# Residual sums and the skip term of a selective scan: from TensorE matmuls to VectorE, with the steps and the filler matmuls set anew

### What is the reference?

```python
h = rmsnorm(x, w_norm1)
z = (h @ W_in.T) * sigmoid(h @ W_gate.T)                    # 384 channels
dt_in, Bm, Cm = split(z @ W_xproj.T)                        # 96, 16, 16
dt = softplus(dt_in @ W_dt.T + b_dt)
h[t] = exp(dt * A) * h[t - 1] + (dt * z) * Bm               # 384 channels x 16 states
y = sum_over_states(h * Cm) + D_skip * z                    # the skip term
x = residual + y @ W_out.T                                  # first residual sum
hf = rmsnorm(x, w_ffn_norm)
out = x + (silu(hf @ W_gate_ffn.T) * (hf @ W_up.T)) @ W_down.T
```

### What was edited?

The D times z term was a matmul with a diagonal matrix that opened each sum over states; it becomes part of the VectorE instruction that takes the sum out of PSUM, in place of a ScalarE copy. The two residual sums were matmuls with the identity that opened the output and down projections; they become additions on VectorE, reading PSUM, in place of ScalarE copies. Many jobs move to other pairs. The unit table changes, and units by which a pair exceeds its budget are carried to the next pairs and lower their fillers. The routing of the third chunk moves behind the first half of the last chunk's exit.

```diff
-        enter_at = {..., 1: [("egate", 0)], 4: [("egate", 1)], 5: [("egate", 2)], 6: [("ez", 0)],
+        enter_at = {..., 1: [("egate", 0)], 2: [("egate", 1)], 5: [("egate", 2)], 6: [("ez", 0)],
...
-        leave_at = {2: [("lout", 0)], 3: [("lout", 1)], 9: [("lturn", 0), ("lturn", 1)], 10: [("lgate", 0)], 11: [("lgate", 1)],
-                    12: [("lup", 0)], 14: [("lup", 1)], 16: [("lgate", 2)], 17: [("lgate", 3)], 19: [("lup", 2)], 20: [("lup", 3)],
+        leave_at = {3: [("lout", 0)], 4: [("lout", 1)], 10: [("lturn", 0), ("lturn", 1)], 11: [("lgate", 0)], 12: [("lgate", 1)],
+                    14: [("lup", 0)], 16: [("lup", 1)], 18: [("lgate", 2)], 19: [("lgate", 3)], 20: [("lup", 2)], 21: [("lup", 3)],
                     22: [("ldown", 0)], 23: [("ldown", 1)]}
-        leave_late = {5: [("lnext", 0), ("lnext", 1)], 6: [("lrout", 0)], 7: [("lrout", 1)], 8: [("lscore", 0)]}
+        leave_late = {6: [("lnext", 0), ("lnext", 1)], 8: [("lrout", 0)], 9: [("lrout", 1)], 10: [("lscore", 0)]}
...
# GpSimd: add_mamba
-                    if c and n in (5, 6):
-                        add_mamba(c - 1, n - 5)
+                    if c and n in (11, 12):
+                        add_mamba(c - 1, n - 11)
...
# ScalarE: leave_out, leave_down and take_y go
...
# TensorE: leave_out, leave_down
-                                      [(ident, x_rows[:, c * CT + 2 * x + j, :])] + [(yT[:, g, t], wout[:, g, :]) for g in range(DG)])
+                                      [(yT[:, g, t], wout[:, g, :]) for g in range(DG)])
...
-                                      [(ident, h_rows[:, c * CT + 2 * x + j, :])] + [(actT0[:, f, t], wdown[:, f, :]) for f in range(FF0)])
+                                      [(actT0[:, f, t], wdown[:, f, :]) for f in range(FF0)])
...
# TensorE: sum_states
-                    pe.matmul(ps[:, Y_BANK, :], diag_d[:, g, :], zT[c % 2][:, g, :], start=True, stop=False)
...
-                                     hc[(2 * q + r // 2) % 4][:, (r % 2) * CN:(r % 2 + 1) * CN], start=False, stop=(i == 3))
+                                     hc[(2 * q + r // 2) % 4][:, (r % 2) * CN:(r % 2 + 1) * CN], start=(i == 0), stop=(i == 3))
...
-            cost = dict(eturn=1, egate=4, ez=4, elow=6, edt=2, ebc=2, lout=6, lturn=1, lgate=4, lup=4, ldown=8, lnext=1, lrout=4,
-                        lscore=1, rank=1)
+            cost = dict(eturn=1, egate=4, ez=4, elow=6, edt=2, ebc=2, lout=4, lturn=1, lgate=4, lup=4, ldown=6, lnext=1, lrout=4,
+                        lscore=4, rank=1)
...
+            def spare_units():
+
+                behind, spare = 0, {}
+                for c in range(NCH):
+                    for n in range(PAIRS):
+                        room = 7 - 2 - (2 if n % 2 else 0) - sum(cost[job[0]] for job in work_at(c, n)) - behind
+                        spare[c, n], behind = max(room, 0), max(-room, 0)
+                return spare
...
# TensorE: keep_busy
-                units = 7 - 2 - (2 if n % 2 else 0) - sum(cost[job[0]] for job in todo)
+                units = spare[c, n]
...
# VectorE
+            def take_y(c, g):
+
+                ve.wait_ge(s_sum, 12 * c + 4 * g + 4)
+                ve.scalar_tensor_tensor(out=yT[:, g, :], in0=zT[c % 2][:, g, :], scalar=col[:, V_DSK + g:V_DSK + g + 1], in1=ps[:, Y_BANK, :],
+                                        op0=ALU.mult, op1=ALU.add).then_inc(s_yfree, 1)
+                ve.drain().then_inc(s_yT, 1)
+
+            def leave_rows(c, x):
+
+                bank, n = seats["lout", c, x]
+                rows, mine = slice(c * CT + 2 * x, c * CT + 2 * x + 2), slice(2 * x, 2 * x + 2)
+                ve.wait_ge(s_wfull[bank], n + 1)
+                ve.tensor_tensor(mr[:, mine, :], ps[:, bank, 0:2 * D].rearrange("p (j d) -> p j d", j=2), x_rows[:, rows, :], ALU.add)\
+                  .then_inc(s_wfree[bank], 1)
+                ve.drain().then_inc(s_mr, 1)
+                stats(mr, 2 * x)
+
+            def leave_sums(c, x):
+
+                bank, n = seats["ldown", c, x]
+                rows = slice(c * CT + 2 * x, c * CT + 2 * x + 2)
+                ve.wait_ge(s_hm, 2 * (c + 1))
+                ve.wait_ge(s_wfull[bank], n + 1)
+                ve.tensor_tensor(h_rows[:, rows, :], ps[:, bank, 0:2 * D].rearrange("p (j d) -> p j d", j=2), h_rows[:, rows, :], ALU.add)\
+                  .then_inc(s_wfree[bank], 1)
+                ve.drain()
+                stats(h_rows[:, c * CT:(c + 1) * CT, :], 2 * x)
...
# VectorE: tile_moments
+                if c and n == 2:
+                    take_y(c - 1, 2)
+                if n in (10, 18):
+                    take_y(c, (n - 10) // 8)
+                if 0 < c < NCH - 1 and n == 23:
+                    leave_sums(c - 1, 0)
+                if c >= 2 and n == 1:
+                    leave_sums(c - 2, 1)
+                    join(mvn)
+                if c and n in (4, 5):
+                    leave_rows(c - 1, n - 4)
+                    if n == 5:
                         join(mvl)
...
# VectorE, behind the scan
-            ve.wait_ge(s_ch, LAST)
-            route_picks(0, E0, 2 * CT, CT)
+            take_y(NCH - 1, 2)
             half_rows(0)
             half_xT(0)
-            route_places(0, E0, 2, 2 * CT, CT, 6)
...
             half_act(0, 3)
+            ve.wait_ge(s_ch, LAST)
+            route_picks(0, E0, 2 * CT, CT)
             half_act(1, 0)
             half_act(1, 1)
+            route_places(0, E0, 2, 2 * CT, CT, 3)
```

More of the change, by code:

```diff
@@ L224, in tower @@
         s_rr, s_hm, s_hf, s_fT, s_sl, s_act = [sem(n) for n in ("s_rr", "s_hm", "s_hf", "s_fT", "s_sl", "s_act")]
-        s_up, s_mr, s_hx, s_ln, s_raws, s_sc0 = [sem(n) for n in ("s_up", "s_mr", "s_hx", "s_ln", "s_raws", "s_sc0")]
+        s_up, s_mr, s_ln, s_raws, s_sc0 = [sem(n) for n in ("s_up", "s_mr", "s_ln", "s_raws", "s_sc0")]
         s_xn, s_rT, s_hr, s_ch = [sem(n) for n in ("s_xn", "s_rT", "s_hr", "s_ch")]
@@ L260, in place @@
             return c, g, m // 2, m % 2
-        enter_at = {0: [("eturn", 0), ("eturn", 1)], 1: [("egate", 0)], 4: [("egate", 1)], 5: [("egate", 2)], 6: [("ez", 0)],
+        enter_at = {0: [("eturn", 0), ("eturn", 1)], 1: [("egate", 0)], 2: [("egate", 1)], 5: [("egate", 2)], 6: [("ez", 0)],
                     7: [("ez", 1)], 8: [("ez", 2)], 13: [("elow", 0)], 15: [("edt", 0), ("edt", 1), ("edt", 2)],
                     17: [("ebc", 0)], 18: [("ebc", 1)]}
-        leave_at = {2: [("lout", 0)], 3: [("lout", 1)], 9: [("lturn", 0), ("lturn", 1)], 10: [("lgate", 0)], 11: [("lgate", 1)],
-                    12: [("lup", 0)], 14: [("lup", 1)], 16: [("lgate", 2)], 17: [("lgate", 3)], 19: [("lup", 2)], 20: [("lup", 3)],
+        leave_at = {3: [("lout", 0)], 4: [("lout", 1)], 10: [("lturn", 0), ("lturn", 1)], 11: [("lgate", 0)], 12: [("lgate", 1)],
+                    14: [("lup", 0)], 16: [("lup", 1)], 18: [("lgate", 2)], 19: [("lgate", 3)], 20: [("lup", 2)], 21: [("lup", 3)],
                     22: [("ldown", 0)], 23: [("ldown", 1)]}
-        leave_late = {5: [("lnext", 0), ("lnext", 1)], 6: [("lrout", 0)], 7: [("lrout", 1)], 8: [("lscore", 0)]}
[L269 to L273, removed]
+        leave_late = {6: [("lnext", 0), ("lnext", 1)], 8: [("lrout", 0)], 9: [("lrout", 1)], 10: [("lscore", 0)]}
+        leave_last = {3: [("lout", 0)], 4: [("lout", 1)], 10: [("lturn", 0), ("lturn", 1)], 11: [("lgate", 0)],
+                      12: [("lgate", 1), ("lup", 0)], 13: [("lup", 1)], 14: [("lgate", 2), ("lgate", 3)], 15: [("lup", 2)],
+                      16: [("lup", 3)], 17: [("ldown", 0)], 18: [("ldown", 1)], 22: [("lnext", 0), ("lnext", 1)],
+                      23: [("lrout", 0), ("lrout", 1), ("lscore", 0)]}
+        rank_at = {15: [("rank", 1)]}
         moment_order = ["h1", "x1", "h2", "x2", "h3", "x3", "r0", "n0", "r1", "n1", "r2", "n2"]
@@ L402, in _ @@
                 c, n = divmod(k, PAIRS)
-                if c + 1 < NCH and n in (21, 22, 23):
-                    store_dt(c + 1, n - 21)
+                if c + 1 < NCH and n in (22, 23):
+                    store_dt(c + 1, n - 22)
+                if c and n == 1:
+                    store_dt(c, 2)
                 if k >= 6:
@@ L637, in _ @@
                             embed_roots(3)
-                    if c and n == 4:
+                    if c and n == 6:
                         leave_root(c - 1)
-                    if c >= 2 and n == 1:
+                    if c >= 2 and n == 2:
                         leave_norm_root(c - 2)
-                    if c == NCH - 1 and n == 17:
+                    if c == NCH - 1 and n == 19:
                         leave_norm_root(c - 1)
@@ L646, in _ @@
                             gate_z(c + 1, (7, 8, 10).index(n))
-                        if n == 17:
+                        if n == 18:
                             add_steps(c + 1, 0)
-                        if n == 18:
                             add_steps(c + 1, 1)
+                        if n == 19:
```

(60 more changed lines are left out.)

### What did one profiled run look like?

The page is one execution under the profiler, slowest core; times in us unless marked ns, Lnnn a source line. Parts: engine busy times, 40 slices in busy tenths (PEclk is TensorE's granted clock), DMA queues, the critical chain, the costliest instruction groups (busy, mean ns, idle before and its releaser), DMA issues.

```text
span 1575.8 us, 21711 instructions
## 1 busy us (share of the span) xinstructions
PE 1349.1 (86%) x6372; PEld 860.4 (55%) x6373; DVE 774.3 (49%) x1468; ACT 562.1 (36%) x957; POOL 512.1 (33%) x544
## 2 busy tenths in 40 slices
PE   5798898998999745889994878998999989999992
PEld 3343433433535635889993654665746655555551
DVE  5597896776877540111114626356354442333333
ACT  2665686766553101322231303415124012222220
POOL 5678796676755610111110000000000351111110
PEclk7899998998998855999996758798888899999997
DMA  5253654344431147989992000000000243545423
GB/s 144 82 139 82 167 134 127 99 115 127 121 94 41 61 116 204 254 239 261 276 270 90 1 1 1 1 0 0 0 1 4 98 143 112 158 134 180 144 75 132
DMA packets 68642, 174.36 MB, mean 111 GB/s; under 512 B 9664, under 2 KB 33856, under 8 KB 68384
## 3 DMA queue, kind: packets, MB, share of 16 engines
q1 hardware_dynamic: 40496, 135.33, 30.4%
q10 hardware_dynamic: 20016, 21.64, 5.5%
q0 software_dynamic: 8064, 16.59, 3.2%
HBM read 151.22 MB, written 22.31 MB: 110 GB/s over the span
## 4 chain that ended last, share of the span: by engine, by line
PE 65%; DVE 10%; issue 5%; DMA 5%; ACT 3%; DVEq 3%; POOLq 2%; POOL 2%; ACTq 2%; SPq 1%
PE ps L1068 35%; PE ps L1428 4%; PE ps L1199 3%; PE ps L1528 3%; PE ps L1410 3%; PE ps L1407 3%; PE ps L1408 2%; DVE arena L1909 2%; DMA arena<-sorted 2%; PE ps L1229 2%; PE ps L1213 2%; PE ps L1418 2%; PE ps L1520 1%; DMA arena<-dt 1%; PE ps L1063 1%
## 5 line engine op out<-in xcount | busy, mean ns | idle before, releaser
L1909 DVE TENSOR_TENSOR_SCAN arena<-arena,ps 128x1024 f32<-128x1024 f32 x96 | 219.6, 2287 | 30.0 <-ACT arena L848 15.0
L671 POOL DMA_INDIRECT token<-arena,ids_i x88 | 85.2, 968 | 425.9 <-DVE arena L2040 208.0
L1068 PE MATMUL ps<-xTF,wreg 96*128 96x512 f32 x352 | 193.4, 694 | 3.8 <-ACT arena L981 2.8
L542 POOL TENSOR_SCALAR x_all<-row_f 128x4 f32<-128x4 f32 (+2 forms) x5 | 1.2, 241 | 433.3 <-DVEq L1820 433.2
L1068 PE MATMUL ps<-xT,wreg 96*128 96x512 f32 (+3 forms) x296 | 134.1, 601 | 7.5 <-DVEq L2138 5.4
L1904 DVE TENSOR_TENSOR ps<-ps,arena 128x1024 f32<-128x1024 f32 x96 | 116.7, 1216 | 34.6 <-PE ps L1199 33.1
L588 POOL TENSOR_TENSOR ew_in<-arena 128x1024 f32<-128x1024 f32 x48 | 112.5, 2355 | 57.2 <-PE ps L1213 40.8
L1199 PE MATMUL ps<-arena,pick 32*128 32x512 f32 x384 | 114.7, 669 | 15.3 <-DVE arena L1909 14.9
L588 POOL TENSOR_TENSOR ew_out<-arena 128x1024 f32<-128x1024 f32 x48 | 112.6, 2354 | 38.4 <-PE ps L1213 24.3
L1068 PEld LDWEIGHTS ps<-xTF,wreg 96*128 96x128 f32 x352 | 72.4, 219 | 91.6 <-issue 85.7
L1068 PE MATMUL ps<-arena 96*128 96x128 f32 (+1 forms) x720 | 100.8, 297 | 2.9 <-issue 2.9
(11 more groups left out here) (291 smaller groups left out, 2364.2 us busy)
## 6 DMA issues: line engine op xcount, KB each, us to landing
arena<-dt SPq DMA_DIRECT2D x62, 512.0 KB, 4.7
ew_in<-dt SPq DMA_DIRECT2D x31, 512.0 KB, 4.6
arena<-in_e_all SPq DMA_DIRECT2D x16, 896.0 KB, 5.3
ew_out<-in_e_out SPq DMA_DIRECT2D x20, 675.0 KB, 8.9
arena<-in_e_out SPq DMA_DIRECT2D x20, 675.0 KB, 8.0
ew_in<-in_e_low ACTq DMA_DIRECT2D x48, 256.0 KB, 2.7
ew_in<-in_e_in SPq DMA_DIRECT2D x20, 576.0 KB, 7.8
arena<-in_e_in SPq DMA_DIRECT2D x20, 576.0 KB, 8.8
```

Source lines behind the costliest of these rows:

```text
L671: pool.indirect_dma_start(token_rows[m], bass.IndirectOffsetOnAxis(ids_i[k][:, 0:1], 0), yb[k], None)\
L1068: last = pe.matmul(o, lhs, rhs, start=(n == 0), stop=(n == len(pairs) - 1))
L1909: ve.tensor_tensor_scan(hid[k % 3], dec[k % 3], bx.rearrange("p x t -> p (x t)"), 0.0, ALU.mult, ALU.add)\
```

### How long did it take before?

| | |
|---|---|
| median of three runs | 1568.07 us (1565.63 to 1572.33) |
| the profiled execution, its own time | 1577.83 us |
| span of the profile | 1575.8 us |
| mean granted TensorE clock | 0.882 |
| TensorE busy in the span | 1349.1 us (86%) |
| VectorE busy | 774.3 us (49%) |
| ScalarE busy | 562.1 us (36%) |
| GpSimd busy | 512.1 us (33%) |

### Faster or slower?

The kernel now needs 2.0% more time.

The changed kernel takes 1600.07 us (1589.77 to 1607.1) where the kernel before takes 1566.85 us (1564.77 to 1572.33): 1.0204 times the time before, 95% interval 1.0165 to 1.0244. It is slower, by about 2%. The profiled execution of the changed kernel took 1607.1 us, with a span of 1605.1 us and a mean granted clock of 0.852; both profiles are of executions some 7 to 11 us above the median of their kernel.

A forecast was written before the change was run, and what follows sets the result against it. The prediction took TensorE to set the pace in the middle chunks and VectorE mostly in the last. It summed 17 + 15 + 10 + 3 - 9 = 36 us of gain, so 1532 us, between 1510 and 1557.

The forecast's parts named there:

- What bounds the stage: Scan, 80 to 511 us: TensorE, busy in nearly all of it, sets the pace in middle chunks, VectorE mostly in the last.
- The 95 us lost: Scan, 80 to 511 us: about 430 us taken against 336 us for 96 pairs of VectorE work, some 95 us lost.
- 17 us from the skip and identity matmuls: Scan: TensorE loses 28.8 us of skip and identity matmuls, of which 17 us were counted on the path.
- 15 us from fewer fillers: Scan: fillers fall from 140 to 63, 77 fewer are 42 us, of which 15 us were counted on the path.
- 10 us from waits for ScalarE's copies: Scan: 10 us on the path come back from waits for ScalarE's copies.
- 16 us of VectorE work, 9 of them charged: Scan: 12 skip and 12 residual additions cost VectorE some 16 us, 9 charged where VectorE is the limit.
- 3 us behind the scan: Behind the scan: routing moves out of the way of the first half, so 3 us come back.
- The way to the other side: Last two chunks: without fillers TensorE pauses, its clock falls, matmuls stretch about 40 us; near 1585 us; slower given 0.06.

### Why was the prediction wrong?

It forecast 1532 us (1510 to 1557), faster with a chance of 0.88; the change measured 1600.07 us, 1.0204 times the time before (1.0165 to 1.0244).

The main cause: the change puts instructions into VectorE's queue that wait for a result which TensorE has just been given to make, in front of the scan of the next pair. VectorE works off its queue in order, so the scan stands; TensorE, which spreads the next pair only when an earlier one has been scanned, then pauses too. In the profile VectorE waits 42.9 us in the scan in front of the new instructions. With the skip sums and one half of the down projection taken one pair later, and nothing else changed, these waits were 15.4 us and the kernel took 1573.34 us, 0.9995 times the time before (0.9954 to 1.0036): all 2 points came back. All ten of its executions (1559.3 to 1577.5 us) lie below all four of the changed kernel (1589.77 to 1607.1 us). With only the down projection's half moved the ratio was 1.0083, so by the ratios that half is worth 1.2 points and the skip sums the other 0.9; six of the ten executions behind the 1.0083 took 1572.4 to 1588.55 us, the other four about 1600 us, so the split is rough.

Point by point:

- *What bounds the stage.* The prediction read TensorE as the pace of the middle chunks, because it was busy nearly all the time, and counted its relief as time. The relief did not come out: even with most of the waits moved away the kernel took the time of before. TensorE's waits for VectorE's scan, from 80 to 520 us, rose from 13.2 to 43.0 us, and the matmuls that stayed took longer: skip, identity and filler matmuls of 69.2 us went (28.8 and 40.4), but busy time in the scan fell only from 414.2 to 397.8 us. The rows fit a loop of four engines that wait for each other. The Trainium skill ("Perfetto Trace Analysis", Identifying the Most-Contended Engine) says that matmul busy time is not a good measure of how close a kernel is to roofline; that fits this trace, where TensorE was 92% busy in the scan before and the change, with less work for it, made the scan longer.
- *The 95 us lost.* It set 96 pairs against the stretch from 80 to 511 us, which holds 93 of the scan instructions. The whole scan took 448.52 us, 112 us more than 96 pairs of VectorE's work. The sum doesn't use this number.
- *17 us from the skip and identity matmuls.* Not found. With only the arithmetic moved, in the old order and with the old fillers, the ratio is 1.0009 (0.9956 to 1.0061). That run has new waits of VectorE for TensorE too (27.0 us in its profile), so a small saving may lie under their cost.
- *15 us from fewer fillers.* The count was nearly right (136 ran before, not 140, and 63 after; the records from 80 to 520 us fell from 266 to 120), the sign was wrong. The carried budget alone, in the kernel before, cost 0.4% (1.0041, 1.0005 to 1.0078).
- *10 us from waits for ScalarE's copies.* These waits of 18.8 us went, but the prediction put at nothing that VectorE would wait in their place for TensorE itself: 42.9 us. This is the step that turned the sign.
- *16 us of VectorE work, 9 of them charged.* The work was sized well (8.1 + 3.3 + 3.3 = 14.7 us for the new instructions in the scan), but it is nearly free: 20.7 us of VectorE instructions that wait for nothing, added to the kernel before, gave a ratio of 1.0031 (0.9989 to 1.0072). VectorE's idle time in the scan fell by that work, from 94.4 to 72.2 us; with the change, and its waits, it stayed at 89.0 us.
- *3 us behind the scan.* It became 7.3 us more. The routing did move out of the way, but in the last chunk the change also moves the router's matmuls from pairs 21 and 22 to pair 23 (lines that the diff above leaves out), ahead of the last sum over states. VectorE waited 12.85 us for that sum, at a granted clock of 0.62. The lost fillers alone can do much of this: in the kernel before, with only the budget carried and so no fillers in the last two chunks, the same stretch went from 10.17 to 16.09 us, at a clock of 0.61. What each of the two is worth in the changed kernel was not separated.
- *The way to the other side.* It named lost fillers and a lower clock, and about 1585 us. The clock did fall, from 0.92 to 0.82 over the scan, and this way can have a part in the outcome, whose size is open. With the fillers of each pair's own budget back (130) the kernel took 1595.96 us, ratio 1.0201 (1.0132 to 1.0270), but its four executions run from 1577.13 to 1606.99 us, and in the fastest, the one profiled, the clock was 0.92 and the scan took 448.90 us, as before the change, with 35.3 us of the new waits still there. No fillers were needed to get the time back: with the waits moved it came back at 63.

With the old arithmetic put back into the new order of jobs, with its 63 fillers, the ratio is 1.0134 (1.0073 to 1.0195), and VectorE's wait for the copy of the down projection, in the same place, is 23.1 us where it was 8.4. So the new order with its fillers is slow by itself, and the carried budget in the old order costs 0.4%. That fits a cost that comes from where the wait stands, whichever engine does the addition; one wait moved in that kernel would show it, and no run did this.

Left open: how much of the cost of each wait is the low clock that goes with it was not separated; when the waits were moved the clock over the scan rose as well, from 0.82 to 0.86. Nor is it shown why, with the waits moved, the time is that of before although the profiled scan is 11 us shorter (437.35 against 448.52 us); 4.9 us of that go to the way out of the scan (15.02 against 10.17 us), and the rest is within the spread of single executions.

### What carries over to other kernels?

Before work moves to an engine that works in order, look at what each moved instruction waits for, and who stands behind it in that queue: a wait of a few microseconds for a result that is only just being made held up everything behind it, while the same instructions one step later cost nothing that could be measured here. Idle time of an engine inside a loop of engines was room for work here, not for waits. Busy time alone did not name the limit: look at who waits for whom. In the kernel before, from 80 to 520 us, VectorE waited 28.4 us for TensorE's spreads, and TensorE 13.2 us for VectorE's scans.

### What did the runs show of the hardware?

TensorE's granted clock can stay at its lower level in a stretch in which the engine is busy nearly all the time: 0.50 from 250 to 270 us of the changed kernel, at 19.50 of 20.00 us busy, behind a single pause of 1.78 us in front of which it had been busy throughout at 1.00. At that level four instructions of 512 columns took 3.78 us, where the same four took 1.98 us at 230 us.
